# A three-LayerNorm decoder layer on one core: inverse standard deviations from GpSimd's power in place of ScalarE's root and VectorE's reciprocal

## Chip, cores and metric

The kernel runs on one core of a Trainium2 chip. The metric is the device time of one execution in microseconds (us); the time before is the median of three runs.

## What is computed

One pre-norm decoder layer on x of 4 x 256 tokens with 256 features: a linear attention with 32 heads of 64, a cross attention with 8 heads against a second input, and a mixture of 64 experts with a shared one, each added to x and each fed from a LayerNorm of x. The LayerNorm, cut from the reference:

```python
def _layernorm(x, axis=-1, eps=1e-05):
    m = jnp.mean(x, axis=axis, keepdims=True)
    v = jnp.var(x, axis=axis, keepdims=True)
    return (x - m) / jnp.sqrt(v + eps)
...
x = x + _L0_attn_ref(_layernorm(x, axis=-1), L0_attn_Wq, L0_attn_Wk, L0_attn_Wv, L0_attn_Wo, L0_attn_bo)
x = x + _L0_xattn_ref(_layernorm(x, axis=-1), ctx_2048, ctx_2048)
x = x + _L0_ffn_ref(_layernorm(x, axis=-1), L0_ffn_gate_weight, L0_ffn_Wg, L0_ffn_Wu, L0_ffn_Wd, L0_ffn_Sg, L0_ffn_Su, L0_ffn_Sd)
```

The attention uses relu(q), relu(k) and a normaliser instead of a softmax; the cross attention uses a softmax over 256 keys; the experts are chosen by a softmax router, 6 of 64 for each token.

## The kernel before

The 1024 tokens lie as 8 tiles of 128 rows (one row to a partition) in x_s. The program is written by hand, one instruction stream for each engine, tied by named semaphores: an engine's instructions run in the order in which its function writes them, and each waits only for the semaphores named ahead of it. Nothing is moved by a scheduler, except that ScalarE's function-table loads are put in automatically, ahead of the first function that the loaded table lacks.

Each LayerNorm runs in two parts of the tiles: 0 to 3 and 4 to 7 in the first, 0 to 5 (done) and 6 and 7 (rest) in the second and third. For each part VectorE takes statistics (row_stats, L769, mean and variance into mv; it raises var_ready), ScalarE takes the root of variance plus eps into std (root, L563; raises std_ready), VectorE inverts it (invert_deviations, L779) and normalises tile by tile into xn_s (normalise, L785; raises xn_ready):

```python
nc.scalar.activation(std[:, r], mv[:, r, 1], ACT.Sqrt, bias=eps_t[:, 0:1]).then_inc(s["std_ready"], 1)
link(nc.vector.reciprocal(rstd[:, r], std[:, r]))
```

Here link is a wait of an engine for its own instruction just issued (Chain, L52).

First LayerNorm: SP loads the 8 tiles of x, with the first weight part behind the first four. TensorE transposes the normalised tiles (transpose_rows, L1080), ScalarE copies them out of PSUM rounded (xT_hi, move_transposed, L569), VectorE makes the remainder (xT_lo, L800), and TensorE projects (L1102) as soon as the first half of xT_lo and the first weight's split are there. A weight is split by ScalarE (w_hi, L580) and GpSimd (w_lo, split, L433); the first group's are split while the first LayerNorm runs.

The attention runs over four groups of heads and four batches (attend, one loop on each engine). At its end VectorE takes statistics of tiles 0 to 5, normalises tiles 0 and 1, adds the last batch's attention (add_attention, L845, raises attn_added), takes statistics of tiles 6 and 7 and normalises the rest. SP stores the normalised rows to DRAM and reloads them with heads on other partitions (load_heads, L368): in its order stand the store of batch 0, six key loads that wait for attn_added, six query loads, and the stores of batches 1 to 3 (L374). GpSimd's next work is the remainders of the keys (low_keys, L474).

The cross attention loops over batches and heads (cross on each engine): scores on TensorE (L1235), maximum and its negative on VectorE (L915, L919), exponential on ScalarE (L668), inverse sums on VectorE (L902), the multiplication on GpSimd (L485), transposes on TensorE, copies of them on ScalarE and VectorE.

Third LayerNorm: statistics of tiles 0 to 5 while the last batch's cross attention ends, then those of 6 and 7; TensorE transposes all eight tiles (L1087), ScalarE copies them (xnT), and TensorE makes the router's logits (L1285) and the shared expert's products (L1296). ScalarE takes the router's exponential (L701) and then the shared expert's Silu (L719). The experts follow, with gathers and scatters by GpSimd's DMA queue.

Of the kernel before, what the change touches and what calls it, by code (L numbers as in the profile page):

```python
# [5 lines left out]
ALU = mybir.AluOpType  # L6
ACT = mybir.ActivationFunctionType
# [7 lines left out]
P = 128  # L15
# [3 lines left out]
EPS = 1e-5  # L19
# [5 lines left out]
TILES = T // P  # L25
# [6 lines left out]
TB = S // P  # L32
# [19 lines left out]
class Chain:  # L52
# [5 lines left out]
    def link(self, ins):  # L58
        ins.then_inc(self.sem, 1)
        self.n += 1  # L60
        self.eng.wait_ge(self.sem, self.n if self.off is None else self.off + self.n)
# [31 lines left out]
def decoder_layer(nc, x_in, ctx_in, wq_in, wk_in, wv_in, wo_in, bo_in, gate_in, wgu_in, wd_in, sgu_in, sd_in, out):  # L93
    ctx = ExitStack()
    with ctx:
        def sb(name, shape, dt=F32):
            return ctx.enter_context(nc.sbuf_tensor(name, shape, dt))
# [22 lines left out]
        pair_no = sb("pair_no", [P, TILES, TOPK])  # L120
        eps_t = sb("eps_t", [P, 1])
        bo_row = sb("bo_row", [1, D])
# [5 lines left out]
        mv = sb("mv", [P, TILES, 2])  # L128
        std = sb("std", [P, TILES])
        rstd = sb("rstd", [P, TILES])  # L130


# [127 lines left out]
        s = {n: sem(n) for n in names}  # L260
# [160 lines left out]
        def _(pool):  # L421
            chain = Chain(pool, s["pool_step"])
            link = chain.link
# [3 lines left out]
            pool.memset(ones_row[:, :], 1.0).then_inc(s["consts"], 1)  # L427
            pool.memset(eps_t[:, :], EPS).then_inc(s["consts"], 1)
            pool.memset(v_s[:, :, :, HEAD:HEAD + 1], 1.0).then_inc(s["consts"], 1)
# [3 lines left out]
            def split(g, part):  # L433
                pool.wait_ge(s["w_hi_ready"], w_split(g, part))
                pool.tensor_tensor(w_lo[:, part, :], w_raw[:, part, :], w_hi[:, part, :].bitcast(F32),  # L435
                                   ALU.subtract).then_inc(s["w_lo_ready"], 1)

            for part in (WQ, WK, WV):
                split(0, part)
# [29 lines left out]
            with pool.Fori(1, GROUPS) as g:  # L469
                for part in range(4):  # L470
                    split(g, part)


# [6 lines left out]
            def cross(b, last=False):  # L480
                for h in range(XH):
                    pool.wait_ge(s["rcp_done"], b * XH + h + 1)
                    i = h % PRING
                    inverse = prs[:, i, :].rearrange("p (m a) -> p m a", a=1).broadcast_to([P, 2, D])
                    pool.tensor_tensor(p_s[:, i, :, :], p_s[:, i, :, :], inverse, ALU.mult).then_inc(s["p_normed"], 1)  # L485

                    if h == 0:
                        low_keys(b, 3)
                    elif h % 2 == 0 and not last:
                        low_keys(b + 1, h // 2 - 1)  # L490
# [3 lines left out]
            with pool.Fori(1, B - 1) as b:  # L494
                cross(b)
            cross(B - 1, last=True)


# [63 lines left out]
        def _(act):  # L562
            def root(n, tiles):  # L563

                act.wait_ge(s["var_ready"], n)
                r = slice(tiles[0], tiles[-1] + 1)
                nc.scalar.activation(std[:, r], mv[:, r, 1], ACT.Sqrt, bias=eps_t[:, 0:1]).then_inc(s["std_ready"], 1)

            def move_transposed(rows, first, to):  # L569
# [11 lines left out]

            act.wait_ge(s["consts"], 5)
            root(1, range(TILES // 2))
            split(0, WQ)
            root(2, range(TILES // 2, TILES))
            move_transposed(range(TILES // 4), 0, xT_hi)

# [44 lines left out]
            for t in range(TB):  # L632
                high_heads(GROUPS * B - 1, t)

            root(3, range(TILES - TB))
            root(4, range(TILES - TB, TILES))


# [57 lines left out]

            root(5, range(TILES - TB))
            root(6, range(TILES - TB, TILES))
            move_transposed(range(TILES // 2), TILES // 2, xnT)
# [62 lines left out]
        def _(dve):  # L762
# [15 lines left out]

            def invert_deviations(n, tiles):  # L779
                dve.wait_ge(s["var_ready"], n)  # L780
                dve.wait_ge(s["std_ready"], n)
                r = slice(tiles[0], tiles[-1] + 1)
                link(nc.vector.reciprocal(rstd[:, r], std[:, r]))

# [8 lines left out]
            for n, tiles in enumerate(halves):  # L793
                invert_deviations(n + 1, tiles)
                normalise(tiles)
# [81 lines left out]
            row_stats(done)  # L877
            invert_deviations(3, done)
            normalise(done[0:TB])
# [3 lines left out]
            normalise(done[TB:])  # L883
            invert_deviations(4, rest)
            normalise(rest)
# [68 lines left out]
            row_stats(rest)  # L954
            invert_deviations(5, done)
            normalise(done)
            invert_deviations(6, rest)
            normalise(rest)
# [24 lines left out]
            groups = iota_e[:, 0:NG].rearrange("p (a n) -> p a n", a=1).broadcast_to([P, TILES, NG])  # L983
            dve.wait_ge(s["consts"], 14)
            for n in range(TOPG):
# [93 lines left out]
        def _(pe):  # L1079
# [9 lines left out]

            pe.wait_ge(s["consts"], 5)  # L1090
            pe.wait_ge(s["bo_loaded"], 16)
# [237 lines left out]
            pe.wait_ge(s["mask_ready"], 1)  # L1329
            pe.wait_ge(s["consts"], 14)  # L1330
            for j in range(TILES):
# [113 lines left out]
```

## Time and profile before

| | us |
|---|---|
| median of three runs | 648.94 (648.25 to 652.45) |
| the profiled execution | 649.25 |
| its span, first to last instruction | 647.5 |
| TensorE busy in it | 537.9 (83%) |
| VectorE, ScalarE, GpSimd busy | 270.9, 245.4, 258.2 |

The profile is of one execution. Its engines are PE (TensorE; PEld is its weight load), DVE (VectorE), ACT (ScalarE), POOL (GpSimd) and SP, which issues DMAs (SPq is its queue). Times in the rows are counted from the start of the span; L12 is line 12 of the kernel.

### The profile page before, as it was taken

Reading aid. Unit: us, or ns where it says so; the run is one execution under the profiler, and the core shown is the slowest. Engines: PE = TensorE matmul, PEld = TensorE weight load, DVE = VectorE, ACT = ScalarE, POOL = GpSimd, SP = SyncE. Lnnn points to the kernel's source line nnn. Section 1 sums busy time; section 2 is a strip of 40 time slices with the busy share of each in tenths; the row PEclk is TensorE's granted clock in tenths of the full one; section 3 lists DMA queues with packets and bytes.
Section 4 is the critical chain, followed back from the end, with each engine's and each line's share of the span. In section 5 each row is a group of like instructions: output and inputs, shape, how many; then the busy total and the mean of one; then the engine's idle time right before and its main releaser. Section 6 shows DMA issues by size and latency. Waiting matters only on the chain.

```text
span 647.5 us, 10006 instructions
## 1 busy us (share of the span) xinstructions
PE 537.9 (83%) x3350; PEld 409.0 (63%) x3350; DVE 270.9 (42%) x626; ACT 245.4 (38%) x569; POOL 258.2 (40%) x243
## 2 busy tenths in 40 slices
PE   2999999999999999626768599876999999999540
PEld 1878878888888888515545466665666566666330
DVE  5233313331333043668787468811222222222188
ACT  2532443243334323068786323200444444444300
POOL 2730221021102100047886014464677777777300
PEclk9999999999999999956685679977999999999955
DMA  8289321002000000074410100001899999998293
GB/s 266 91 327 317 103 70 33 29 30 68 0 0 0 0 0 1 15 223 105 115 49 0 46 20 1 1 0 47 246 291 290 280 258 296 279 288 282 78 331 120
DMA packets 43576, 80.86 MB, mean 125 GB/s; under 512 B 5899, under 2 KB 19445, under 8 KB 43541
## 3 DMA queue, kind: packets, MB, share of 16 engines
q1 hardware_dynamic: 37397, 68.34, 33.9%
q0 software_dynamic: 6144, 12.08, 6.5%
q8 instruction: 19, 0.31, 0.2%
q14 instruction: 16, 0.13, 0.1%
HBM read 65.18 MB, written 15.73 MB: 125 GB/s over the span
## 4 chain that ended last, share of the span: by engine, by line
PE 63%; DVE 12%; DMA 10%; issue 6%; ACT 4%; POOL 3%; SPq 2%; DVEq 0%; POOLq 0%; ACTq 0%
PE ps L1102 25%; PE ps L1353 8%; DMA xe<-h_rows,src_row 7%; PE ps L1369 6%; PE ps L1148 5%; DVE ysum L1074 3%; PE ps L1135 3%; PE ps L1245 2%; PE ps L1296 2%; PE ps L1257 2%; DVE aT_lo L842 2%; PE ps L1380 2%; PE ps L1157 2%; PE ps L1345 2%; PE ps L1311 2%
## 5 line engine op out<-in xcount | busy, mean ns | idle before, releaser
L435 POOL TENSOR_TENSOR w_lo<-w_raw,w_hi 128x1024 fp32r<-128x1024 f32 x16 | 38.1, 2391 | 172.4 <-ACT w_hi L580 172.4
L1353 PE MATMUL ps<-wgu_s,xeT 128*96 128x352 f32 x256 | 87.9, 466 | 0.0
L541 POOL DMA_INDIRECT xe<-h_rows,src_row x64 | 62.5, 976 | 32.1 <-issue 13.4
L1047 DVE COPY xeT<-ps 128x192 f32<-128x192 f32 x64 | 22.9, 358 | 121.3 <-PE ps L1345 121.3
L547 POOL DMA_INDIRECT y_rows<-oe,dst_row x64 | 60.3, 942 | 25.0 <-ACT oe L748 14.9
L1369 PE MATMUL ps<-wd_s,heT 96*96 96x256 f32 x256 | 65.7, 380 | 0.0
L1353 PEld LDWEIGHTS ps<-wgu_s,xeT 128*96 128x96 f32 x256 | 42.2, 166 | 24.2 <-issue 1.1
L1102 PE MATMUL ps<-w_hi,xT_hi 128*128 128x512 f32 x128 | 53.6, 419 | 0.0
L1102 PE MATMUL ps<-w_hi,xT_lo 128*128 128x512 f32 x128 | 50.3, 393 | 0.0
L1102 PE MATMUL ps<-w_lo,xT_hi 128*128 128x512 f32 x128 | 50.0, 391 | 0.0
L1245 PE MATMUL ps<-ident,p_s 128*128 128x128 f32 x128 | 27.2, 351 | 25.6 <-DVE pT_s L908 16.1
L485 POOL TENSOR_TENSOR p_s<-p_s,prs 128x512 f32<-128x512 f32 x32 | 38.7, 1209 | 18.8 <-DVE prs L902 18.8
L608 ACT ACTIVATE k_s<-ps 128x512 f32<-128x512 f32 x32 | 19.1, 598 | 70.8 <-PE ps L1102 70.8
L477 POOL TENSOR_TENSOR k_st<-k_raw,k_st 32x512 fp32r<-32x512 f32 x16 | 21.0, 1315 | 58.1 <-ACT k_st L644 58.1
L748 ACT ACTIVATE oe<-ps,w_slot 96x256 f32<-96x256 f32 x64 | 30.1, 470 | 34.9 <-PE ps L1369 34.9
L842 DVE TENSOR_TENSOR aT_lo<-ps,aT_hi 128x512 fp32r<-128x512 f32 x32 | 22.1, 692 | 45.7 <-ACT aT_hi L592 45.7
L1369 PEld LDWEIGHTS ps<-wd_s,heT 96*96 96x96 f32 x256 | 36.7, 163 | 6.9 <-issue 0.2
L738 ACT ACTIVATE he_a<-ps 96x176 f32<-96x176 f32 x64 | 20.0, 313 | 53.8 <-PE ps L1353 53.8
L1245 PEld LDWEIGHTS ps<-ident,p_s 128*128 128x128 f32 x128 | 18.5, 179 | 31.8 <-POOL p_s L485 17.2
L1102 PE MATMUL ps<-w_hi,aT_hi 128*128 128x256 f32 x128 | 38.5, 301 | 0.0
L603 ACT ACTIVATE qT<-ps 128x512 f32<-128x512 f32 x32 | 19.2, 599 | 47.1 <-PE ps L1102 47.1
L819 DVE COPY kv_s<-ps 64x260 f32<-64x260 f32 x32 | 13.6, 426 | 55.5 <-PE ps L1135 55.3
(165 smaller groups left out, 1181.6 us busy)
## 6 DMA issues: line engine op xcount, KB each, us to landing
wgu_s<-in_wgu SPq DMA_DIRECT2D x64, 352.0 KB, 11.8
wd_s<-in_wd SPq DMA_DIRECT2D x64, 176.0 KB
y_rows<-zeros SPq DMA_DIRECT2D x16, 384.0 KB, 6.1
y_t<-y_rows SPq DMA_DIRECT2D x8, 768.0 KB, 5.2
k_raw<-in_ctx SPq DMA_DIRECT2D x24, 128.0 KB, 2.6
q_raw<-q_rows SPq DMA_DIRECT2D x24, 128.0 KB, 2.9
w_raw<-in_wq SPq DMA_DIRECT2D x4, 512.0 KB, 6.4
w_raw<-in_wk SPq DMA_DIRECT2D x4, 512.0 KB, 3.8
```

The costliest lines, as they stand in the source:

```text
L435: pool.tensor_tensor(w_lo[:, part, :], w_raw[:, part, :], w_hi[:, part, :].bitcast(F32), ALU.subtract).then_inc(s["w_lo_ready"], 1)
L485: pool.tensor_tensor(p_s[:, i, :, :], p_s[:, i, :, :], inverse, ALU.mult).then_inc(s["p_normed"], 1)
L541: pool.indirect_dma_start(xe[:, e % RING, :], None, h_rows, bass.IndirectOffsetOnAxis(ap=src_row[:, e:e + 1], axis=0), bounds_check=row_bo ...
L547: pool.indirect_dma_start(y_rows, bass.IndirectOffsetOnAxis(ap=dst_row[:, e:e + 1], axis=0), oe[:, e % RING, :], None, bounds_check=y_boun ...
L748: nc.scalar.mul(oe[:, e % RING, :], ps[0:CAP, 4 + e % 2, 0:D], w_slot[:, e:e + 1]).then_inc(s["oe_moved"], 1)
L842: nc.vector.tensor_tensor(aT_lo[:, :, cols], ps[:, AT, :].rearrange("p (a n) -> p a n", a=PAIRS), aT_hi[:, :, cols].bitcast(F32), ALU.subt ...
L1047: nc.vector.tensor_copy(xeT[:, e % 2, :, :].rearrange("p k n -> p (k n)"), ps[:, 2, 0:KT * CAP]).then_inc(s["xeT_moved"], 1)
L1102: ins = pe.matmul(bank, lhsT, rhs, start=(n == 0), stop=(n == 3 * len(pairs) - 1))
L1148: ins = pe.matmul(ps[:, HO + p // 2, (p % 2) * w:(p % 2 + 1) * w], qT[:, p, (b * TB + t) * P:(b * TB + t + 1) * P], kv_s[:, p, :, :].rearr ...
L1245: ins = pe.transpose(ps[:, PT, q * P:(q + 1) * P], p_s[:, h % PRING, m, k * P:(k + 1) * P], ident[:, :])
L1353: ins = pe.matmul(ps[0:CAP, e % 2, 0:2 * M], xeT[:, e % 2, k, :], wgu_s[:, e % RING, k * 2 * M:(k + 1) * 2 * M], start=(k == 0), stop=(k = ...
L1369: ins = pe.matmul(ps[0:CAP, 4 + e % 2, 0:D], heT[:, e % 2, k, :], wd_s[:, e % RING, k * D:(k + 1) * D], start=(k == 0), stop=(k == 1))
```

## The change

ScalarE's root and VectorE's reciprocal go. GpSimd gets a root of its own for each of the six parts: it waits for the statistics, adds eps, waits for that addition, and raises the sum to the power -1/2, with a tile of -0.5 as exponents, straight into rstd. VectorE waits for std_ready and normalises. The constant eps_t goes and minus_half comes, by which the counts on the semaphore consts are one lower. GpSimd executes its first two roots ahead of the first weight split, the next two behind the last weight split and ahead of the keys of the cross attention, and the last two behind its last multiplication of the cross attention.

```diff
             pool.memset(ones_row[:, :], 1.0).then_inc(s["consts"], 1)
-            pool.memset(eps_t[:, :], EPS).then_inc(s["consts"], 1)
+            link(pool.memset(minus_half[:, :], -0.5))
...
+            def root(n, tiles):
+
+                pool.wait_ge(s["var_ready"], n)
+                r = slice(tiles[0], tiles[-1] + 1)
+                link(pool.tensor_scalar(std[:, r], mv[:, r, 1], EPS, None, ALU.add))
+                pool.tensor_tensor(rstd[:, r], std[:, r], minus_half[:, r], ALU.pow).then_inc(s["std_ready"], 1)
+
+            root(1, range(TILES // 2))
+            root(2, range(TILES // 2, TILES))
             for part in (WQ, WK, WV):
                 split(0, part)
...
+            pool.wait_ge(s["pool_step"], chain.n)
+            root(3, range(TILES - TB))
+            root(4, range(TILES - TB, TILES))
...
             cross(B - 1, last=True)
+            root(5, range(TILES - TB))
+            root(6, range(TILES - TB, TILES))
...
-            act.wait_ge(s["consts"], 5)
-            root(1, range(TILES // 2))
             split(0, WQ)
-            root(2, range(TILES // 2, TILES))
...
-            def invert_deviations(n, tiles):
+            def take_roots(n, tiles):
                 dve.wait_ge(s["var_ready"], n)
                 dve.wait_ge(s["std_ready"], n)
-                r = slice(tiles[0], tiles[-1] + 1)
-                link(nc.vector.reciprocal(rstd[:, r], std[:, r]))
...
-            invert_deviations(4, rest)
+            take_roots(4, rest)
             normalise(rest)
```

The other calls change in the same way: ScalarE's roots 3 to 6 go, and VectorE's six calls of invert_deviations become take_roots. By this order ScalarE has two table loads: one at the start, ahead of its first instruction, and one ahead of the first Silu. Three stood between them before: ahead of the first exponential of the cross attention, ahead of the roots of the third LayerNorm, and ahead of the router's exponential.

On GpSimd at the start of the program, before (w_lo is the remainder of a weight, L441 to L443 clear tiles for later stages):

```order
L427 MEMSET ones_row 1x128
L428 MEMSET eps_t 128x1
L429 MEMSET v_s 128x16
L430 MEMSET kv_s 128x520
L435 TENSOR_TENSOR w_lo<-w_raw,w_hi 128x1024 x3
L441 MEMSET sd_s 96x1024
L442 MEMSET wd_s 96x4096
L443 MEMSET zeros 128x768
```

The same place of the changed kernel, with its own line numbers:

```order
L427 MEMSET ones_row 1x128
L428 MEMSET minus_half 128x8
L429 MEMSET v_s 128x16
L430 MEMSET kv_s 128x520
L442 TENSOR_SCALAR std<-mv 128x4
L443 TENSOR_TENSOR rstd<-std,minus_half 128x4
L442 TENSOR_SCALAR std<-mv 128x4
L443 TENSOR_TENSOR rstd<-std,minus_half 128x4
L435 TENSOR_TENSOR w_lo<-w_raw,w_hi 128x1024 x3
L450 MEMSET sd_s 96x1024
L451 MEMSET wd_s 96x4096
L452 MEMSET zeros 128x768
```

The two additions and two powers stand ahead of the first weight split.

On VectorE at the second LayerNorm, before (aT_lo is the last of the attention, L850 adds it to x, q_st begins the cross attention):

```order
L842 TENSOR_TENSOR aT_lo<-ps,aT_hi 128x4x128 x2
L773 BN_STATS stats<-x_s 128x6 x6
L776 BN_AGGR mv<-stats 128x2 x6
L783 RECIPROCAL rstd<-std 128x6
L787 TENSOR_SCALAR xn_s<-x_s,mv,rstd 128x256 x2
L850 TENSOR_TENSOR x_s<-x_s,ps 128x512
L773 BN_STATS stats<-x_s 128x6 x2
L776 BN_AGGR mv<-stats 128x2 x2
L787 TENSOR_SCALAR xn_s<-x_s,mv,rstd 128x256 x4
L783 RECIPROCAL rstd<-std 128x2
L787 TENSOR_SCALAR xn_s<-x_s,mv,rstd 128x256 x2
L896 TENSOR_TENSOR q_st<-q_raw,q_st 32x512 x3
```

The same place of the changed kernel:

```order
L839 TENSOR_TENSOR aT_lo<-ps,aT_hi 128x4x128 x2
L772 BN_STATS stats<-x_s 128x6 x6
L775 BN_AGGR mv<-stats 128x2 x6
L784 TENSOR_SCALAR xn_s<-x_s,mv,rstd 128x256 x2
L847 TENSOR_TENSOR x_s<-x_s,ps 128x512
L772 BN_STATS stats<-x_s 128x6 x2
L775 BN_AGGR mv<-stats 128x2 x2
L784 TENSOR_SCALAR xn_s<-x_s,mv,rstd 128x256 x6
L893 TENSOR_TENSOR q_st<-q_raw,q_st 32x512 x3
```

The reciprocals of both parts are gone, and the normalisations of tiles 2 to 7 stand in a row.

On GpSimd at the second LayerNorm, before (the last weight split of the loop, then the keys and the multiplications of the cross attention):

```order
L435 TENSOR_TENSOR w_lo<-w_raw,w_hi 128x1024
L469 REGISTER_ALU
L469 COMPARE_AND_BRANCH
L477 TENSOR_TENSOR k_st<-k_raw,k_st 32x512 x3
L485 TENSOR_TENSOR p_s<-p_s,prs 128x512
L477 TENSOR_TENSOR k_st<-k_raw,k_st 32x512
L485 TENSOR_TENSOR p_s<-p_s,prs 128x512 x2
```

The same place of the changed kernel:

```order
L435 TENSOR_TENSOR w_lo<-w_raw,w_hi 128x1024
L478 REGISTER_ALU
L478 COMPARE_AND_BRANCH
L442 TENSOR_SCALAR std<-mv 128x6
L443 TENSOR_TENSOR rstd<-std,minus_half 128x6
L442 TENSOR_SCALAR std<-mv 128x2
L443 TENSOR_TENSOR rstd<-std,minus_half 128x2
L489 TENSOR_TENSOR k_st<-k_raw,k_st 32x512 x3
L497 TENSOR_TENSOR p_s<-p_s,prs 128x512
```

Both roots of the second LayerNorm stand between the loop over the weights and the first keys.

## Rows read from the trace of the kernel before

**Rows 1.** The page's chain that ended last, by engine.

```profile
PE 63%; DVE 12%; DMA 10%; issue 6%; ACT 4%; POOL 3%; SPq 2%; DVEq 0%; POOLq 0%; ACTq 0%
```

**Rows 2.** Timeline of the first LayerNorm: start, duration, engine, line, instruction, [idle before <-releaser].

```profile
5.32 0.38 DVE L776 BATCH_NORM_AGGREGATE mv<-stats 128x2 f32<-128x6 f32 x4
...
8.77 2.34 POOL L435 TENSOR_TENSOR w_lo<-w_raw,w_hi 128x1024 fp32r<-128x1024 f32 x1 [6.51 <-ACT w_hi L580]
...
10.15 0.38 DVE L776 BATCH_NORM_AGGREGATE mv<-stats 128x2 f32<-128x6 f32 x4
...
10.62 1.60 DVE L787 TENSOR_SCALAR xn_s<-x_s,mv,rstd 128x256 f32<-128x256 f32 x4
...
12.35 1.38 DVE L787 TENSOR_SCALAR xn_s<-x_s,mv,rstd 128x256 f32<-128x256 f32 x4
...
13.65 1.30 DVE L800 TENSOR_TENSOR xT_lo<-ps,xT_hi 128x512 fp32r<-128x512 f32 x2
...
15.01 0.79 PE L1102 MATMUL ps<-xT_hi,w_hi 128*128 128x512 f32 x1 [1.40 <-DVE xT_lo L800]
```

**Rows 3.** Timeline of the second LayerNorm, end of the attention.

```profile
271.65 0.51 DVE L776 BATCH_NORM_AGGREGATE mv<-stats 128x2 f32<-128x6 f32 x6
...
272.83 0.73 DVE L787 TENSOR_SCALAR xn_s<-x_s,mv,rstd 128x256 f32<-128x256 f32 x2
273.48 0.68 DVE L850 TENSOR_TENSOR x_s<-x_s,ps 128x512 f32<-128x512 f32 x1
...
274.19 3.02 SPq L372 DMA_DIRECT2D k_raw<-in_ctx  x6
...
276.60 0.74 DVE L787 TENSOR_SCALAR xn_s<-x_s,mv,rstd 128x256 f32<-128x256 f32 x2
277.26 2.79 SPq L372 DMA_DIRECT2D q_raw<-q_rows  x6
...
280.09 1.53 SPq L376 DMA_DIRECT2D q_rows<-xn_s  x3
```

**Rows 4.** Timeline of the third LayerNorm, end of the cross attention.

```profile
365.44 0.25 DVE L776 BATCH_NORM_AGGREGATE mv<-stats 128x2 f32<-128x6 f32 x2
...
365.79 2.03 DVE L787 TENSOR_SCALAR xn_s<-x_s,mv,rstd 128x256 f32<-128x256 f32 x6
...
366.67 3.59 PE L1087 MATMUL ps<-ident,xn_s 128*128 128x128 f32 x16 [2.55 <-DVE xn_s L787]
```

**Rows 5.** ScalarE's table loads by line: busy us, mean ns | idle before, releaser.

```profile
L567 ACT ACT_TABLE_LOAD x2 | 2.6, 1283 | 5.8 <-DVE mv L776 5.8
...
L668 ACT ACT_TABLE_LOAD x1 | 1.3, 1283 | 0.0
L701 ACT ACT_TABLE_LOAD x1 | 1.3, 1283 | 0.0
```

**Rows 6.** Timeline around the table loads: the first, and what ScalarE waited for.

```profile
283.54 1.28 ACT L668 ACT_TABLE_LOAD   x1
...
285.46 0.47 ACT L668 ACTIVATE p_s<-ps,nmx 128x256 f32<-128x256 f32 x1 [0.63 <-DVE nmx L919]
...
365.72 0.29 ACT L567 ACTIVATE std<-mv,eps_t 128x2 f32<-128x2 f32 x1 [3.93 <-DVE mv L776]
...
377.22 0.63 ACT L701 ACTIVATE sc<-lg 128x512 f32<-128x512 f32 x1 [5.03 <-DVE lg L969]
```

**Rows 7.** VectorE's reciprocals of the LayerNorms: duration in ns, least, median and most.

```profile
L783 DVE RECIPROCAL rstd<-std x6: 145/158/191, 10.4 to 367.7; 128x4 f32<-128x4 f32 x2, 128x6 f32<-128x6 f32 x2, 128x2 f32<-128x2 f32 x2
```

**Rows 8.** GpSimd's groups by line and shape: busy us, mean ns | idle before.

```profile
L530 POOL TENSOR_TENSOR what<-chosen_e,pair_no 128x3072 f32<-128x3072 f32 x1 | 5.3, 5330 | 0.0
...
L456 POOL TENSOR_SCALAR_AFFINE_SELECT slot_is_own<-slot_is_own 96x1 f32<-96x1 f32 x1 | 0.2, 183 | 0.1
```

**Rows 9.** Timeline of the cross attention: a reciprocal of VectorE releases GpSimd.

```profile
286.51 0.17 DVE L902 RECIPROCAL prs<-psm 128x2 f32<-128x2 f32 x1 [0.29 <-ACT p_s L668]
286.76 1.04 POOL L485 TENSOR_TENSOR p_s<-p_s,prs 128x512 f32<-128x512 f32 x1 [4.01 <-DVE prs L902]
```

More of the change, by code:

```diff
@@ L120, in decoder_layer @@
         pair_no = sb("pair_no", [P, TILES, TOPK])
-        eps_t = sb("eps_t", [P, 1])
         bo_row = sb("bo_row", [1, D])
@@ L130, in decoder_layer @@
         rstd = sb("rstd", [P, TILES])
+        minus_half = sb("minus_half", [P, TILES])
         ctx_b = sb("ctx_b", [P, KT, D])
@@ L562, in _ @@
         def _(act):
-            def root(n, tiles):
-                act.wait_ge(s["var_ready"], n)
-                r = slice(tiles[0], tiles[-1] + 1)
-                nc.scalar.activation(std[:, r], mv[:, r, 1], ACT.Sqrt, bias=eps_t[:, 0:1]).then_inc(s["std_ready"], 1)
             def move_transposed(rows, first, to):
@@ L633, in _ @@
                 high_heads(GROUPS * B - 1, t)
-            root(3, range(TILES - TB))
-            root(4, range(TILES - TB, TILES))
             def high_part(st, raw, loaded, ready, b, pair):
@@ L695, in _ @@
                     move_pT(B - 1, h)
-            root(5, range(TILES - TB))
-            root(6, range(TILES - TB, TILES))
             move_transposed(range(TILES // 2), TILES // 2, xnT)
@@ L777, in row_stats @@
                 ins.then_inc(s["var_ready"], 1)
-            def invert_deviations(n, tiles):
+            def take_roots(n, tiles):
                 dve.wait_ge(s["var_ready"], n)
                 dve.wait_ge(s["std_ready"], n)
-                r = slice(tiles[0], tiles[-1] + 1)
-                link(nc.vector.reciprocal(rstd[:, r], std[:, r]))
             def normalise(tiles):
@@ L793, in _ @@
             for n, tiles in enumerate(halves):
-                invert_deviations(n + 1, tiles)
+                take_roots(n + 1, tiles)
                 normalise(tiles)
@@ L877, in _ @@
             row_stats(done)
-            invert_deviations(3, done)
+            take_roots(3, done)
             normalise(done[0:TB])
@@ L954, in _ @@
             row_stats(rest)
-            invert_deviations(5, done)
+            take_roots(5, done)
             normalise(done)
-            invert_deviations(6, rest)
+            take_roots(6, rest)
             normalise(rest)
@@ L983, in _ @@
             groups = iota_e[:, 0:NG].rearrange("p (a n) -> p a n", a=1).broadcast_to([P, TILES, NG])
-            dve.wait_ge(s["consts"], 14)
+            dve.wait_ge(s["consts"], 13)
             for n in range(TOPG):
@@ L1088, in transpose_rows @@
                     ins.then_inc(s["xT_made"], 1)
-            pe.wait_ge(s["consts"], 5)
+            pe.wait_ge(s["consts"], 4)
             pe.wait_ge(s["bo_loaded"], 16)
@@ L1329, in _ @@
             pe.wait_ge(s["mask_ready"], 1)
-            pe.wait_ge(s["consts"], 14)
+            pe.wait_ge(s["consts"], 13)
             for j in range(TILES):
```

## The prediction

> **What bounds the kernel now.** I read the chain that ended last first, then the activations and table loads by line, then three stretches of the timeline, one for each LayerNorm. The chain [rows 1] puts 63% of the span on TensorE, 12% on VectorE, 10% on DMA, and 4% and 3% on ScalarE and GpSimd. So work removed from ScalarE is worth time only where something waits for it, and the six small roots lie in only three places where they could be waited for. I looked at each for the last wait before TensorE goes on.
>
> First LayerNorm [rows 2]: VectorE finishes the second half's statistics at 10.15 + 0.38 = 10.53, normalises four tiles from 10.62 and four from 12.35, makes the low part of the transposed tokens from 13.65 to 14.95, and TensorE's projections start at 15.01. The statistics of the first half were ready at 5.32 + 0.38 = 5.70, so its root has almost 5 us of cover; the root of the second half is needed when the first four tiles are normalised. GpSimd has its first weight split at 8.77, for 2.34 us, also needed by the projections.
>
> Second LayerNorm [rows 3]: statistics of tiles 0 to 5 end at 271.65 + 0.51 = 272.16; normalising starts at 272.83, 0.67 later; then VectorE adds the last attention block at 273.48, and this releases SP's six key loads at 274.19, behind which its query loads stand (277.26). Nothing covers that 0.67: VectorE waits for the root, and SP for VectorE. The second part (tiles 6 and 7, 276.60) is stored only behind the query loads, by the SP row at 280.09, and has 2.7 us to spare.
>
> Third LayerNorm [rows 4]: the root of tiles 0 to 5 was done 3.93 us before the last one began [rows 6]; the statistics of the last two tiles end at 365.44 + 0.25 = 365.69, normalising runs from 365.79, and TensorE's sixteen transposes from 366.67 take 3.59 us, 0.224 each, so they are paced by TensorE itself once begun.
>
> **The change part by part.** Three table loads of ScalarE are gone by the order: one ahead of the softmax's first exponential, one ahead of the third LayerNorm's roots (the second of the two at that line), one ahead of the router's exponential. Each took 1.283 us [rows 5]. What lies beside them: behind the first, started at 283.54, ScalarE still sat idle 0.63 us until VectorE's negated maximum came [rows 6]; behind the load and the root of the third LayerNorm it sat idle 3.93 us, until the next statistics; behind the router's load 5.03 us, until VectorE had the logits [rows 6]. So I cost all three at nothing, and what would bring a gain is only that cover going: 0.63 us is the thinnest. The load at the kernel's start now has no wait and falls under the loading of the tokens. The six roots of ScalarE go as well.
>
> The six reciprocals go: 0.158 us each [rows 7]. On the path lie one in the first LayerNorm and one in the third: 2 x 0.16 = 0.32 us off. (Two are removed in each; I count one, since the other is made up by the transposes and copies between VectorE and TensorE.) The one in the second is inside the 0.67 us, below.
>
> What is added: on GpSimd, an addition, a semaphore step and a power for each part, six times. The nearest row to the small addition is the one-column selection: 0.183 us, with a gap of 0.1 ahead of it for the link to the instruction before [rows 8]. The hop from VectorE to GpSimd: the reciprocal of 286.51 + 0.17 = 286.68 releases GpSimd at 286.76, 0.08 [rows 9]; I take the same back. The power, d, stands in no row. Below: a power of six columns should not be shorter than that selection of one, 0.18. Above: the longest arithmetic operation of GpSimd in the profile, 5.33 us [rows 8], though its 3072 columns are far from six. Nothing excludes that the sum falls below nothing, so the ends of d go into it below. I take 1.04 us, the 512-column multiplication of rows 9: the nearest row of GpSimd that does arithmetic, and I assume that a power costs far more in each element than one multiplication, so that its few columns cost more than a bare instruction.
>
> From the end of the statistics to normalising is then 0.08 + 0.18 + 0.1 + d + 0.08 = 0.44 + d.
> - Second LayerNorm: 0.44 + d in place of 0.67, all on the path: d - 0.23, with d = 1.04: +0.81. Behind the waiting normalisation on VectorE stand the attention addition and, through it, SP's twelve loads.
> - First LayerNorm: the second root arrives at 10.53 + 0.44 + d = 12.01; VectorE, without both reciprocals, wants it at 12.35 - 0.32 = 12.03. Hidden, barely. TensorE is due at 15.01 - 0.16 = 14.85 and stands 15.01 - 12.35 = 2.66 behind the second four tiles, so the path is longer only from d = 14.85 - 2.66 - 10.97 = 1.22. On GpSimd the weight split is queued behind the power: it would end at 10.89 + d + 2.34 = 14.27, before 14.85, late from d = 1.62. The second group's first weight load on SP waits for that split; behind it stands a load that waits for a later split anyway, so nothing follows.
> - Third LayerNorm: the first root has over 3.93 us of cover; the second arrives at 365.69 + 0.44 + d = 367.17 while VectorE still normalises six tiles (365.63 + 2.03 = 367.66). TensorE reaches the last four transposes at 366.51 + 12 x 0.224 = 369.20 and needs that pair started by 368.42: late from d = 2.29.
> Sum: d - 0.23 - 0.32 = d - 0.55 up to d = 1.22; twice as steep to 2.29 (+2.81 there); three times beyond. With d = 1.04 it is +0.49. The ends: d = 0.18 gives -0.37, d = 5.33 gives 2.81 + 3 x 3.04 = +11.93. The profiled execution took 649.25 (span 647.5 and 1.75 around it), so 649.74; it lies 0.31 above the median of the three runs, 648.94, and on that the forecast is 649.4.
>
> **The rivals.**
> - The power is long, each time. It decides "slower by over 1%" (6.49 us) from d = 2.29 + (6.49 - 2.81)/3 = 3.52 us, at all three LayerNorms at once: TensorE then waits for GpSimd before the projections, SP's key loads start late, and the last transposes wait. With d = 5.33, the time is 660.9. For it: a plain multiplication of 512 columns already takes 1.04 us there [rows 9], and a power should be far more work in each element. Against it: only 2 to 6 columns.
> - Only the first power is long, whatever a first execution brings with it. It starts at 5.70 + 0.08 + 0.18 + 0.1 = 6.06 and is wanted at 10.62 - 0.16 - 0.08 = 10.38, so 4.32 us are free. At 5.33 us it ends at 11.39, VectorE starts 1.01 us late, all else follows: 650.4. The Trainium skill (GPSIMD Engine Reference, section 2.1, Instruction dispatch) puts the first call of a freshly loaded kernel at about 6 us; with 1.04 for the power itself that would end at 13.10, 2.72 us late, an estimate of 652.1. No run here shows it so far.
> - The table loads were on the path after all: 3 x 1.283 = 3.85 off, 649.4 - 3.85 = 645.6. The idle time behind each speaks against it [rows 6].
> - The Trainium skill (ScalarE: Activation LUTs, What ACT_TABLE_LOAD costs) adds a drain of about 1.38 us to each load, 2.66 together; on the path, three would be worth 7.98, an estimate of 641.4. The trace agrees on the load, 1.283, and not on the drain: the load of 283.54 with 2.66 would end at 286.20, and the exponential behind it began at 285.46 [rows 6].
>
> **How the numbers follow.** The forecast, with powers alike and d from 0.18 to 2.29: 0.66, and its own range is 648.6 to 651.8. First power long: 0.12. All powers longer than 2.29: 0.18, of which 0.12 over 3.52. Table loads on the path, or other gains from a shifted order in the cross attention: 0.04, half of it over 1%. So slower by over 1%: 0.12; faster: 0.02; within: 0.86. One per cent, 6.5 us, is about what a measurement of this kernel can tell from no change. The range goes to 656, d of some 3.4, and down to 647, a little under d = 0.18 for the spread of the runs themselves; about 0.16 is left out.
>
> **What would show it.** The power's rows on GpSimd give d. Right: the three table loads gone; ScalarE's exponentials still wait for VectorE's maximum; 0.44 + d between the second LayerNorm's statistics and its normalising, SP's key loads later by d - 0.23; TensorE's projections at 14.85, and the last transposes without a wait for the final pair. Wrong: d over 1.22, seen as TensorE or VectorE waiting for GpSimd in the first LayerNorm; a first power unlike the others; an exponential that starts earlier against its maximum than before.

## The result, and the profile after

The changed kernel took 653.45 us (median of 20 runs, 649.98 to 655.74); the kernel before, in 20 runs beside it, 649.68 (647.95 to 653.8). The ratio is 1.0045, with a 95% interval of 1.0027 to 1.0063: slower by 2.9 us (1.8 to 4.1). That is inside the stated range and within 1%, and it is some six times the forecast +0.49. The profiled execution has a span of 651.9 us.

The powers first: GpSimd's groups by line and shape in the changed kernel (busy us, mean ns | idle before).

```profile
L443 POOL TENSOR_TENSOR rstd<-std,minus_half 128x6 f32<-128x6 f32 x2 | 2.7, 1356 | 0.2
L443 POOL TENSOR_TENSOR rstd<-std,minus_half 128x4 f32<-128x4 f32 x2 | 2.1, 1046 | 0.2
...
L443 POOL TENSOR_TENSOR rstd<-std,minus_half 128x2 f32<-128x2 f32 x2 | 1.7, 832 | 0.2
...
L442 POOL TENSOR_SCALAR std<-mv 128x6 f32<-128x6 f32 x2 | 0.5, 250 | 52.9 <-DVE mv L775 52.9
```

A power takes 0.83 us for 2 columns, 1.05 for 4, 1.36 for 6: about 0.57 + 0.13 for each column. The addition takes 0.24 to 0.30. The assumed d of 1.04 was near; what it does to the three LayerNorms was not as worked out.

First LayerNorm, timeline of the changed kernel, for [rows 2]:

```profile
9.04 0.38 DVE L775 BATCH_NORM_AGGREGATE mv<-stats 128x2 f32<-128x6 f32 x4
9.34 1.35 DVE L784 TENSOR_SCALAR xn_s<-x_s,mv,rstd 128x256 f32<-128x256 f32 x4
9.51 0.30 POOL L442 TENSOR_SCALAR std<-mv 128x4 f32<-128x4 f32 x1 [2.83 <-DVE mv L775]
9.89 1.04 POOL L443 TENSOR_TENSOR rstd<-std,minus_half 128x4 f32<-128x4 f32 x1
...
10.92 2.33 POOL L435 TENSOR_TENSOR w_lo<-w_raw,w_hi 128x1024 fp32r<-128x1024 f32 x1
11.05 3.33 DVE L784 TENSOR_SCALAR xn_s<-x_s,mv,rstd 128x256 f32<-128x256 f32 x4 [0.35 <-POOL rstd L443]
...
14.30 1.28 DVE L797 TENSOR_TENSOR xT_lo<-ps,xT_hi 128x512 fp32r<-128x512 f32 x2
...
15.63 0.79 PE L1099 MATMUL ps<-xT_hi,w_hi 128*128 128x512 f32 x1 [3.57 <-DVE xT_lo L797]
```

The statistics end at 9.04 + 0.38 = 9.42 (x came earlier here than in [rows 2]; that differs between executions). The second power ends at 10.93, and VectorE starts tiles 4 to 7 at 11.05, hardly late. But these four take 3.33 us in place of 1.38. The weight split, which the powers pushed back, starts at 10.92 and runs beside them; that it is the cause is tested below (p1_swap, wq_first_pow). The line's own rows show that it is one instruction that is stretched, to about the length of the split. VectorE's normalising in the changed kernel, durations in ns, least, median and most:

```profile
L784 DVE TENSOR_SCALAR xn_s<-x_s,mv,rstd x24: 380/408/2364, 9.3 to 370.4; 128x256 f32<-128x256 f32 x24
```

One took 2364 ns where the median is 408, and the split takes 2.33 us. It is the first of the four: it starts at 11.05 and ends at 13.41, 0.16 us after the split (10.92 + 2.33 = 13.25). TensorE's first projection comes 15.63 - 9.42 = 6.21 us after the statistics; in [rows 2] it was 4.48.

Second LayerNorm, timeline of the changed kernel, for [rows 3]:

```profile
272.23 0.51 DVE L775 BATCH_NORM_AGGREGATE mv<-stats 128x2 f32<-128x6 f32 x6
272.90 0.25 POOL L442 TENSOR_SCALAR std<-mv 128x6 f32<-128x6 f32 x1 [51.38 <-DVE mv L775]
273.24 1.36 POOL L443 TENSOR_TENSOR rstd<-std,minus_half 128x6 f32<-128x6 f32 x1
274.70 0.74 DVE L784 TENSOR_SCALAR xn_s<-x_s,mv,rstd 128x256 f32<-128x256 f32 x2 [1.97 <-POOL rstd L443]
275.35 0.68 DVE L847 TENSOR_TENSOR x_s<-x_s,ps 128x512 f32<-128x512 f32 x1
...
276.06 3.02 SPq L372 DMA_DIRECT2D k_raw<-in_ctx  x6
```

From the end of the statistics, 272.74, to normalising at 274.70 are 1.96 us, in place of 0.67: a hop of 0.16, the addition, a gap of 0.09, the power of 1.36 and a hop of 0.10. All of the 1.29 us reaches SP's key loads.

Third LayerNorm, timeline of the changed kernel, for [rows 4]:

```profile
368.04 0.25 DVE L775 BATCH_NORM_AGGREGATE mv<-stats 128x2 f32<-128x6 f32 x2
368.20 2.64 DVE L784 TENSOR_SCALAR xn_s<-x_s,mv,rstd 128x256 f32<-128x256 f32 x8
...
368.76 0.83 POOL L443 TENSOR_TENSOR rstd<-std,minus_half 128x2 f32<-128x2 f32 x1
...
369.06 3.65 PE L1084 MATMUL ps<-ident,xn_s 128*128 128x128 f32 x16 [2.33 <-DVE xn_s L784]
```

Normalising starts without a reciprocal ahead of it, eight tiles run in one piece, the second power (368.76 to 369.59) ends well before tile 6, and the transposes start 0.77 us after the statistics in place of 0.98.

The table loads, for [rows 6]: ScalarE's first exponential, and the router's.

```profile
287.33 0.47 ACT L669 ACTIVATE p_s<-ps,nmx 128x256 f32<-128x256 f32 x1 [1.67 <-DVE nmx L916]
```

```profile
381.96 0.63 ACT L700 ACTIVATE sc<-lg 128x512 f32<-128x512 f32 x1 [8.63 <-DVE lg L966]
```

Without the loads ScalarE sits idle longer (1.67 and 8.63 us, in place of 0.63 and 5.03), and VectorE ends the wait as before. Of the 3.60 us that the second grew by, 1.28 are the load; most of the rest is the router's products, which took longer.

One thing more differs between the two profiles: the router's 32 products, 4.79 us before, took 7.09 us. TensorE's granted clock over them, from the windows of the changed kernel (busy times of PE, PEld, DVE, ACT, POOL, then the clock):

```profile
373.30:380.40 7.10, 7.02 (x33) 7.02 (x34) 0.00 (x0) 0.03 (x1) 0.74 (x2) 0.50 0.26 90
```

It is 0.50, the lower of its two levels (1.2 GHz), throughout, after the transposes at the same level; in the kernel before it was 0.75 on average from 371 to 376 us, where its products ran. The repeats below belong to this.

### The profile page after: what moved, and what is told of

The parts are those of the page before. It is cut to its first block, busy times and chain, and to the rows that moved or that the text cites. A ratio compares the mean times of both kernels' runs of the same rounds, so it can differ in the third digit from the quotient of the medians.

```text
span 651.9 us, 10003 instructions
## 1 busy us (share of the span) xinstructions
PE 541.4 (83%) x3350; PEld 412.1 (63%) x3350; DVE 270.6 (42%) x620; ACT 239.6 (37%) x560; POOL 267.0 (41%) x255
## 4 chain that ended last, share of the span: by engine, by line
PE 60%; DVE 12%; DMA 8%; issue 7%; POOL 7%; ACT 3%; SPq 2%; POOLq 0%; DVEq 0%; ACTq 0%
PE ps L1099 25%; PE ps L1350 7%; DMA xe<-h_rows,src_row 6%; PE ps L1366 5%; PE ps L1145 5%; DVE ysum L1071 3%; PE ps L1132 3%; POOL y_rows L561 2%; PE ps L1242 2%; PE ps L1254 2%; POOL xe L555 2%; PE ps L1293 2%; DVE aT_lo L839 2%; PE ps L1154 2%; PE ps L1377 2%
## 5 line engine op out<-in xcount | busy, mean ns | idle before, releaser
L1342 PEld LDWEIGHTS ps<-ident,xe 96*128 96x128 f32 x128 | 15.8, 144 | 32.8 <-DMA xe<-h_rows,src_row 20.6
```

## The experiments

The columns of the table are read from one profile each: first LayerNorm, when GpSimd starts the first weight split, when the statistics end, when the first projection starts; second, from the statistics to normalising; third, from the statistics to the first transpose, and the time of the router's products. Ratios are against the kernel before. Each edit is shown in its main lines, against the kernel named with it.

| kernel | ratio (95% interval) | split | statistics | projection | second | third | router |
|---|---|---|---|---|---|---|---|
| before | 1 | 8.77 | 10.53 | 15.01 | 0.67 | 0.98 | 4.79 |
| before_a | | 8.38 | 9.51 | 14.62 | 0.67 | 0.99 | 7.09 |
| before_b | | 8.23 | 9.41 | 14.47 | 0.66 | 0.99 | 3.79 |
| changed | 1.0045 (1.0027 to 1.0063) | 10.92 | 9.42 | 15.63 | 1.96 | 0.77 | 7.09 |
| after_a | | 11.79 | 10.29 | 16.50 | 1.97 | 0.76 | 7.09 |
| after_b | | 11.42 | 9.92 | 16.14 | 1.97 | 0.76 | 7.09 |
| p1_only | 1.0032 (1.0009 to 1.0055) | 12.04 | 10.54 | 16.75 | 2.01 | 0.99 | 3.79 |
| p1_free_load | 1.0032 (1.0008 to 1.0056) | 11.31 | 9.81 | 16.02 | 0.67 | 0.99 | 3.79 |
| p2_only | 1.0012 (0.9992 to 1.0031) | 8.76 | 9.97 | 15.00 | 2.00 | 0.99 | 7.09 |
| p3_only | 0.9996 (0.9977 to 1.0015) | 8.38 | 9.50 | 14.62 | 0.66 | 0.76 | 4.60 |
| p1_swap | 1.0023 (0.9998 to 1.0048) | 8.96 | 10.05 | 15.41 | 1.97 | 0.77 | 4.60 |
| double_pow | 1.0082 (1.0054 to 1.0111) | 11.75 | 9.28 | 16.46 | 3.27 | 0.77 | 7.09 |
| wq_first_pow | 1.0009 (0.9988 to 1.0029) | 6.41 | 9.21 | 14.38 | 1.97 | 0.76 | 4.64 |
| wq_first_p3 | 0.9988 (0.9968 to 1.0008) | 6.49 | 9.37 | 13.82 | 0.66 | 0.77 | 7.09 |

**p1_only: the powers in the first LayerNorm alone.** ScalarE's root and VectorE's reciprocal stay in the other two. Against the changed kernel:

```diff
 def take_roots(n, tiles):
     dve.wait_ge(s["std_ready"], n)
+    if (n + 1) // 2 not in (1,):
+        r = slice(tiles[0], tiles[-1] + 1)
+        link(nc.vector.reciprocal(rstd[:, r], std[:, r]))
...
-            pool.wait_ge(s["pool_step"], chain.n)
-            root(3, range(TILES - TB))
-            root(4, range(TILES - TB, TILES))
...
+            act.wait_ge(s["consts"], 5)
+            root(3, range(TILES - TB))
+            root(4, range(TILES - TB, TILES))
```

> Only the first LayerNorm takes its roots from GpSimd; the second and third keep ScalarE's root and VectorE's reciprocal. In the changed kernel VectorE's normalising of tiles 4 to 7 took 3.33 us beside GpSimd's weight split, against 1.38 before. Theory (the two share a way to the memory, and the split, now pushed behind the powers, runs beside the normalising): those four take about 3.3 us again, TensorE's first projection starts about 6.2 us after the end of the second half's statistics (4.48 before), and the time is some 1.7 us above before. Rival (VectorE only waits for the second power): the four take 1.4 us, the first projection starts at most 4.9 us after the statistics, the time is within 0.4 us of before.

Measured: tiles 4 to 7 took 3.33 us again and the first projection came 6.21 us after the statistics, so the theory on the first LayerNorm stands. The time is 2.1 us above before (0.6 to 3.6). But the second LayerNorm, meant to be as before, took 2.01 us: ScalarE now needs the root's table there. In its timeline the load waited for the statistics and then held up the root:

```profile
275.04 1.28 ACT L578 ACT_TABLE_LOAD   x1 [3.31 <-DVE mv L784]
276.34 0.30 ACT L578 ACTIVATE std<-mv,eps_t 128x6 f32<-128x6 f32 x1
```

**p1_free_load: the same with that load out of the way.** The wait for the constants moves from ahead of the root to the start of the program. Against p1_only:

```diff
             split(0, WQ)
+            act.wait_ge(s["consts"], 5)
             move_transposed(range(TILES // 4), 0, xT_hi)
...
-            act.wait_ge(s["consts"], 5)
             root(3, range(TILES - TB))
```

> As p1_only (GpSimd's powers in the first LayerNorm alone), but ScalarE's wait for the constants stands earlier, so that the root's table load ahead of the second LayerNorm has no wait of its own. In p1_only that load took its place behind the statistics, and normalising started 2.01 us after them in place of 0.67. Theory: the load now falls under the end of the attention, normalising starts 0.67 us after the statistics, the first projection still starts 6.2 us after the first statistics, and the time is about 1.3 us above before and 1.3 us below p1_only. Rival (the load costs its 1.28 us wherever it stands): 1.95 us again and the time of p1_only.

Measured: the load has no wait and lies under the end of the attention; the root waits for the statistics only.

```profile
270.09 1.28 ACT L578 ACT_TABLE_LOAD   x1
273.34 0.30 ACT L578 ACTIVATE std<-mv,eps_t 128x6 f32<-128x6 f32 x1 [1.97 <-DVE mv L784]
```

Normalising starts after 0.67 us. So one table load on the path costs 2.01 - 0.67 = 1.34 us, and nothing off it. The time is 2.1 us above before (0.5 to 3.6), which fits the 1.3 expected; it equals that of p1_only, and the 1.34 us between the two, clear in the profiles, is not resolved by the times.

**p2_only: the powers in the second LayerNorm alone**, with ScalarE's root and VectorE's reciprocal in the other two. Against the changed kernel:

```diff
+    if (n + 1) // 2 not in (2,):
...
-            root(1, range(TILES // 2))
-            root(2, range(TILES // 2, TILES))
             for part in (WQ, WK, WV):
                 split(0, part)
```

> Only the second LayerNorm takes its roots from GpSimd. Theory: the addition, the power of 6 columns (1.36 us) and the hops are all on the path: normalising starts 1.95 us after the statistics of tiles 0 to 5 in place of 0.67, SP's key loads are 1.3 us late, the first LayerNorm is as before (4.48 us to the first projection), and the time is 1.3 us above before. Rival (the cross attention gives the delay back, or adds to it): a time equal to before, or 2 us and more above it.

Measured: 2.00 us to normalising, first projection at 15.00. I had expected the 4.48 us of [rows 2] from the statistics to it, and it was 5.03, at almost the same absolute time: the statistics do not set it in the kernel before (below). The time is 0.8 us above before (-0.5 to 2.0), which holds the 1.3 of the theory and also no change at all, so by the time alone the rival is not excluded. Nor do the profiles show the delay carried on to the third LayerNorm in each execution. From the end of the second LayerNorm's statistics to the end of the third's are 92.9 to 93.6 us (mean 93.3) in the six profiles that start normalising after 0.66 or 0.67 us, and 92.3 to 95.6 us (mean 94.35) in the six that start after 1.96 to 2.00. That is 1.05 us more on average, near the 1.29, but less than the spread. The granted clock differs along this stretch too (0.67 from 310 to 350 us in the changed kernel's profile, 0.79 in after_a), but it does not order the times alone: 95.55 and 92.32 us there, and 94.65 in p1_swap at 0.77. So the cause of the spread stays open.

**p3_only: the powers in the third LayerNorm alone.** VectorE's lines against the changed kernel, ScalarE's against the kernel before:

```diff
+    if (n + 1) // 2 not in (3,):
...
-            root(5, range(TILES - TB))
-            root(6, range(TILES - TB, TILES))
             move_transposed(range(TILES // 2), TILES // 2, xnT)
```

> Only the third LayerNorm takes its roots from GpSimd; two table loads of ScalarE go (ahead of its roots and ahead of the router's exponential). Theory: normalising starts 0.2 us earlier against the statistics, nothing else changes, and the time is 0.2 us below before, no difference that can be measured. In the changed kernel the router's 32 products took 7.09 us in place of 4.79, at a granted clock of 0.50 throughout. If that follows from the change in this LayerNorm, they take about 7.1 us here and the time is 2 us above before; if it is a matter of where the clock stands in one execution, they may take either.

Measured: 0.76 us to the transposes, two loads gone, and no difference in time (-0.3 us, -1.5 to 1.0). The router's products took 4.60 us here. The interval also covers whatever the power in this LayerNorm by itself does to the clock at the router: at most 1.0 us.

**p1_swap: GpSimd's first weight split between its first two roots.** Against the changed kernel:

```diff
             root(1, range(TILES // 2))
+            split(0, WQ)
             root(2, range(TILES // 2, TILES))
-            for part in (WQ, WK, WV):
+            for part in (WK, WV):
                 split(0, part)
```

> The changed kernel with GpSimd's first weight split ahead of its second root in place of behind it, all else as changed. Theory (split and normalising of tiles 4 to 7 disturb each other): the split ends before VectorE's normalising of tiles 4 to 7 begins, these take 1.4 us again in place of 3.33, and the first projection starts about 4.9 to 5.3 us after the statistics in place of 6.2, so the time is about 1 us below the changed kernel. Rival (the normalising is slow for another reason, such as the power's result being read): 3.3 us again, and the time is 0.5 us or more above the changed kernel, as the second power comes later.

Timeline of the first LayerNorm:

```profile
8.96 2.34 POOL L435 TENSOR_TENSOR w_lo<-w_raw,w_hi 128x1024 fp32r<-128x1024 f32 x1 [2.27 <-ACT w_hi L589]
...
9.67 0.38 DVE L776 BATCH_NORM_AGGREGATE mv<-stats 128x2 f32<-128x6 f32 x4
9.97 2.45 DVE L785 TENSOR_SCALAR xn_s<-x_s,mv,rstd 128x256 f32<-128x256 f32 x4
...
11.62 1.05 POOL L443 TENSOR_TENSOR rstd<-std,minus_half 128x4 f32<-128x4 f32 x1
...
12.77 1.38 DVE L785 TENSOR_SCALAR xn_s<-x_s,mv,rstd 128x256 f32<-128x256 f32 x4 [0.36 <-POOL rstd L443]
...
15.41 0.80 PE L1100 MATMUL ps<-xT_hi,w_hi 128*128 128x512 f32 x1 [1.62 <-DVE xT_lo L798]
```

With no split beside them, tiles 4 to 7 take 1.38 us, though their power comes last of all; now tiles 0 to 3, which meet the split, take 2.45 us where they took 1.35. One instruction of 1479 ns holds the stretch: it starts at 9.97 and ends at 11.45, 0.15 us after the split. The power's result is not what is slow to read; the stretch follows the split. The first projection comes 5.36 us after the statistics (expected 4.9 to 5.3). The time is 1.5 us above before, 1.4 below the changed kernel by the ratios, though their intervals overlap.

**double_pow: each power twice, the first into a tile that nothing reads.** Against the changed kernel:

```diff
+                pool.tensor_tensor(spare[:, r], std[:, r], minus_half[:, r], ALU.pow)
                 pool.tensor_tensor(rstd[:, r], std[:, r], minus_half[:, r], ALU.pow).then_inc(s["std_ready"], 1)
```

> The changed kernel with each power executed twice, the first time into a tile that nothing reads. Theory (the power is on the path in the first two LayerNorms and hidden in the third): normalising in the second starts 1.96 + 1.3 = 3.3 us after the statistics, the first projection comes about 1.0 us later than 6.2 after its statistics, the third LayerNorm is unchanged, and the time is 2.3 us above the changed kernel. Rival (the powers are hidden, the change's cost lies elsewhere, in the clock or the cross attention): the time of the changed kernel within 1 us. If one long first execution were to blame, the second copy would be far shorter than the first.

Timeline of the second LayerNorm:

```profile
273.22 0.51 DVE L777 BATCH_NORM_AGGREGATE mv<-stats 128x2 f32<-128x6 f32 x6
...
274.23 1.36 POOL L444 TENSOR_TENSOR spare<-std,minus_half 128x6 f32<-128x6 f32 x1
275.57 1.32 POOL L445 TENSOR_TENSOR rstd<-std,minus_half 128x6 f32<-128x6 f32 x1
277.00 0.73 DVE L786 TENSOR_SCALAR xn_s<-x_s,mv,rstd 128x256 f32<-128x256 f32 x2 [3.27 <-POOL rstd L445]
```

Normalising starts after 3.27 us, the first projection comes 7.18 after its statistics, and the third LayerNorm stays at 0.77. The ratio is 0.0037 above the changed kernel's, 2.4 us, as against 2.3 expected; by the intervals of the two ratios this is known to some 2 us only. The profile is sharper: what a power adds delays the work behind it in the first two LayerNorms (by 0.97 and 1.31 us) and not in the third. First and second copy take nearly the same time (1.05 and 1.00 us at the first, 1.36 and 1.32 here), so no long first execution is in it.

**wq_first_pow: the first weight loaded ahead of x and split ahead of the first root,** with the powers of the changed kernel. Against that kernel:

```diff
+            load_weights(0, WQ)
             for j in range(TILES // 2):
                 sp.dma_start(x_s[:, j, :], x_in[j * P:(j + 1) * P, :]).then_inc(x_loaded[j], 16)
-            load_weights(0, WQ)
...
+            split(0, WQ)
             root(1, range(TILES // 2))
             root(2, range(TILES // 2, TILES))
-            for part in (WQ, WK, WV):
+            for part in (WK, WV):
```

> The changed kernel, but SP loads the first weight part ahead of x, and GpSimd splits it ahead of its first root. Theory (the first LayerNorm loses by the collision of split and normalising alone): the split ends before any normalising starts, all eight tiles take about 0.35 us each with a short wait for the second power, the first projection starts 4.4 to 4.7 us after the statistics in place of 6.2, and the time is about 1.3 us below the changed kernel, 1.5 us above before. Rival (the powers themselves are what costs there): 5.5 us or more, the time of the changed kernel.

The split ran from 6.41 to 8.76, and all eight tiles took 2.91 us with no instruction stretched (407 to 414 ns each). The projection came after 5.17 us, above the 4.4 to 4.7 expected: the first root now stands behind the split, its power ended at 10.10, and VectorE waited 1.01 us for that. The time is 0.6 us above before (-0.8 to 1.9): that fits most of the first LayerNorm's loss being gone and the second's remaining (1.97 us), but by the time alone it is not told from no change.

**wq_first_p3: an attempt to beat both.** The same order of loads and splits, with ScalarE's roots in the first two LayerNorms and the power in the third. ScalarE's lines against the kernel before:

```diff
+            split(0, WQ)
             act.wait_ge(s["consts"], 5)
             root(1, range(TILES // 2))
-            split(0, WQ)
             root(2, range(TILES // 2, TILES))
```

> A version meant to beat both: GpSimd's powers in the third LayerNorm alone, ScalarE's root in the first two, and SP, ScalarE and GpSimd take the first weight part ahead of x and of the first root. Theory: the collision is gone here too, the first projection starts about 4.3 us after the statistics and no later than 14.5 us in the span (15.0 before), the third LayerNorm is 0.2 us shorter, and the time is 0.5 to 1.0 us below before, which five rounds will hardly tell from no change. Rival (in the kernel before the split does not delay the normalising): the first projection at 15.0, the time of before.

Timeline of the first LayerNorm:

```profile
6.49 2.35 POOL L437 TENSOR_TENSOR w_lo<-w_raw,w_hi 128x1024 fp32r<-128x1024 f32 x1 [4.10 <-ACT w_hi L591]
...
8.99 0.38 DVE L784 BATCH_NORM_AGGREGATE mv<-stats 128x2 f32<-128x6 f32 x4
...
9.66 1.38 DVE L796 TENSOR_SCALAR xn_s<-x_s,mv,rstd 128x256 f32<-128x256 f32 x4
...
11.17 1.38 DVE L796 TENSOR_SCALAR xn_s<-x_s,mv,rstd 128x256 f32<-128x256 f32 x4
...
13.82 0.80 PE L1111 MATMUL ps<-xT_hi,w_hi 128*128 128x512 f32 x1 [1.40 <-DVE xT_lo L809]
```

Both fours take 1.38 us, and the first projection starts at 13.82, the earliest of all, 4.45 us after the statistics (4.3 expected). The time is 0.8 us below before (-2.1 to 0.5): no difference that can be claimed, though the profile agrees with the theory.

**Repeats of both kernels**, unedited, for the router's products and the first LayerNorm.

> The kernel before, once more, for the router's 32 products (4.79 us in its first profile, 7.09 in that of the changed kernel, 3.79 to 7.09 in the experiments) and for the start of the projections. Theory (the granted clock at that place differs from one execution to the next): another value than 4.79 in at least one of the two repeats of each kernel. Rival (it follows from the kernel): 4.8 in both repeats of before, 7.1 in both of the changed one. The first projection should start 6.2 us after GpSimd begins the first weight split.

> A second repeat of the kernel before: the router's products at 4.8 us if their pace follows from the kernel, any of 3.8 to 7.1 if it differs between executions; the first projection 6.2 us after GpSimd begins the first weight split.

> The changed kernel once more: the first projection 6.2 us after the end of the first LayerNorm's statistics, normalising in the second 1.96 us after its statistics. The router's products: 7.1 us if their pace follows from the kernel, any of 3.8 to 7.1 if it differs between executions.

> A second repeat of the changed kernel: the same expectation, 6.2 and 1.96 us in the first two LayerNorms, and for the router's products 7.1 us if their pace follows from the kernel, any of 3.8 to 7.1 if it differs between executions.

The first projection and the second LayerNorm came as expected (table). In the kernel before, the router's products took 4.79, 7.09 and 3.79 us; the granted clock of the last, window of before_b:

```profile
371.00:376.00 5.00, 5.00 (x37) 4.54 (x38) 1.23 (x2) 1.16 (x1) 0.66 (x2) 1.00 0.38 128
```

It is 1.00, the upper level (2.4 GHz); in before_a it was 0.50 over the products. So in the kernel before their pace differs between executions, with the level of the clock. In the changed kernel it was 7.09 three times, as the rival had it. Over all profiles, those with the power in the third LayerNorm had 7.09 five times and about 4.6 three times; those without had 3.79 three times, 4.79 once and 7.09 twice. That the change makes the slow case more frequent is possible (the means differ by 1.1 us) and is not settled by 14 profiles.

## Why the prediction came out as it did

- The table loads were costed at nothing, and that held: the exponentials still wait for VectorE, and p3_only shows no gain that can be measured. The drain that the Trainium skill adds to each load (ScalarE: Activation LUTs, What ACT_TABLE_LOAD costs) is not in the runs: in p1_only a load on the path cost 1.34 us, not 2.66.
- The power was taken as 1.04 us without a row for it, and measured 0.83, 1.05 and 1.36. In the second LayerNorm it is the one of six columns that counts, so d was 0.32 too small there; the addition (0.25 against 0.18) and the first hop (0.16 against 0.08) make up the rest: +1.29 in place of +0.81. The mechanism up to SP's key loads was right, the size was off.
- The third LayerNorm: 0.21 us gained, 0.16 forecast; the second power is hidden, and in double_pow two of them still are (0.77 us).
- No first power was long: in the changed kernel the first took 1.05 us at 5.63 and the next 1.04 at 9.89, not the 5.33 or more of that rival.
- The step that failed is the first LayerNorm, "Hidden, barely" and 0.16 us gained. I worked out when the power ends, when the weight split ends and what TensorE needs, and took VectorE's 1.38 us for four tiles as fixed. I did not ask what the split, pushed back by the powers, would now run beside. The rows show it: VectorE's normalising is stopped until GpSimd's split ends. The instruction that meets the split ends 0.14 to 0.16 us after it in four profiles where the two met: at 11.25 against 11.11 in the kernel before, 10.87 against 10.72 in before_a, 11.45 against 11.30 in p1_swap and 13.41 against 13.25 in the changed kernel. So it waits for the end, however long that is, and is not merely slowed. The Trainium skill states this (SBUF — State Buffer, Who interferes with whom): a VectorE tensor_scalar in its two-port mode and a GpSimd instruction exclude each other for the whole instruction of the one that starts first. The traces agree: one normalising of 2364 ns for a split of 2.33 us in the changed kernel, and in p1_swap the stretch moves with the split (no row tells the mode of the normalising). They do not agree for the power, which is a GpSimd instruction too: at 9.89 in the changed kernel it ran beside the first four tiles, and neither it (1.04 us) nor they (1.35 us) were held up.

The same collision was in the kernel before, and I had read past it. In [rows 2] the first four tiles took 1.60 us, the next 1.38. In before_a the four take longer still. Its timeline:

```profile
8.38 2.34 POOL L435 TENSOR_TENSOR w_lo<-w_raw,w_hi 128x1024 fp32r<-128x1024 f32 x1 [6.13 <-ACT w_hi L580]
...
9.13 0.38 DVE L776 BATCH_NORM_AGGREGATE mv<-stats 128x2 f32<-128x6 f32 x4
...
9.60 2.24 DVE L787 TENSOR_SCALAR xn_s<-x_s,mv,rstd 128x256 f32<-128x256 f32 x4
...
11.97 1.38 DVE L787 TENSOR_SCALAR xn_s<-x_s,mv,rstd 128x256 f32<-128x256 f32 x4
...
14.62 0.79 PE L1102 MATMUL ps<-xT_hi,w_hi 128*128 128x512 f32 x1 [1.40 <-DVE xT_lo L800]
```

and the durations of that line in before_a:

```profile
L787 DVE TENSOR_SCALAR xn_s<-x_s,mv,rstd x24: 383/409/1272, 9.6 to 368.8; 128x256 f32<-128x256 f32 x24
```

Before, the first projection stands 6.24 us behind the start of the split in all five profiles with that order (before, before_a, before_b, p2_only, p3_only), while its distance from the statistics runs from 4.48 to 5.12. So it was the split, by way of VectorE, that set it, not the statistics as I had it. In the changed kernel it stands 6.21 us behind the statistics in all five (changed, after_a, after_b, p1_only, p1_free_load), and 4.71 behind the split: the split now waits for the powers, which wait for the statistics. By the means of these fives the first projection is at 14.74 before and 16.21 after: +1.46 us. The two means are rough: the statistics, which come when x does, end 0.21 us later in the second five (10.00 against 9.78), and that is no work of the change.

The sum by parts: 1.46 + 1.29 - 0.21 = 2.54 us, against 2.9 measured (1.8 to 4.1). It stands 2.05 above the +0.49 of the prediction: 1.62 of that from the first LayerNorm (-0.16 there), 0.48 from the second, -0.05 from the third. The times of the three parts measured alone agree: 2.1 (p1_free_load) + 0.8 - 0.3 = 2.6 us. The rest is within the interval; the clock at the router's products and in the cross attention may be in it, and is left open.

None of the rivals came: no power over 2.29 us, no long first one, no gain from the loads. The forecast's own range, 648.6 to 651.8, also rested on the missed step and does not hold the measured median of 653.45 (nor 648.94 x 1.0045 = 651.9); the full range does. That is luck: it was made that wide for powers of up to 3.4 us, and the powers were short.

## What to carry to other kernels

When an instruction is put ahead of another in an engine's order, ask not only who waits for the one pushed back, but what it will now run beside: here GpSimd's subtraction over 1024 columns stopped VectorE's normalising until it ended, which is seen as one duration far above the line's median. A table load was worth its 1.3 us only where it stood between a result and its reader; look at how long ScalarE sits idle behind it before counting on the gain. A short power on GpSimd cost about a microsecond here against 0.3 + 0.16 for root and reciprocal, and was free only where it had cover.

## What the runs showed of the hardware

- GpSimd's power of fp32 columns: 0.83, 1.05, 1.36 us for 2, 4 and 6 columns of 128 partitions, and the first of 4 columns no longer than the next (1.05 and 1.04 us in the changed kernel).
- A power of 4 columns beside VectorE's normalising did not hold it up (9.89 in the changed kernel: the four tiles took 1.35 us), while the split did. In wq_first_pow a power of 4 columns beside it took 1.24 us in place of 1.05.
- Where an automatic table load stood against its instruction's waits went with how many there were: with two waits ahead of the root the load began only behind the statistics and put 1.34 us onto the path (p1_only, 275.04), with one it ran ahead of them (p1_free_load, 270.09).
